# First quads of a target-attention kernel: two transposed in a row, one copy split over two engines, and layer 1's second quad moved ahead of the rest of the setup

## The diff under test

In SyncE's queue the load of quad 0 now goes out ahead of the projection weights. TensorE runs two identity products rather than four before the first transpose, transposes quads 0 and 1 in a row, and then does the target's matmuls. VectorE copies the first pair of quad 0 and ScalarE the second, with a semaphore of its own. ScalarE copies quad 1 ahead of `UA`. Layer 1 of quad 1 now comes before the transpose of quad 2 and the setup of layer 2; ScalarE copies quad 2 after its tanh of quad 0's hidden units and quad 3 after that of quad 1's; VectorE adds the targets to quad 1's hidden units ahead of the layer 2 weights. After the first group nothing is changed.

```diff
--- before.py
+++ after.py
@@ -176,6 +176,7 @@
         s_aset = sem("scalar_setup")
         s_lifted = sem("quad_transposed_by_tensor")
         s_copied = sem("quad_copied_by_scalar")
+        s_half = sem("second_pair_copied_by_scalar")
         s_x1 = sem("quad_transposed")
         s_x2 = sem("products_written")
         s_l1a = sem("layer1_first_units_done")
@@ -269,8 +270,8 @@
         @block.sync
         def _(sp):
             sp.dma_start(tgt_sb[:, :, :], tgt_v).then_inc(s_tgt, 16)
+            load_first(sp, 0)
             sp.dma_start(proj_t2[:, :, :], proj_w[0:D, :].unsqueeze(1).to_broadcast([D, 2, D])).then_inc(s_proj, 16)
-            load_first(sp, 0)
             sp.dma_start(w1_sb[0:D, :, :], w1.rearrange("(n d) h -> d n h", d=D)).then_inc(s_w1, 16)
             for u in range(1, FIRST):
                 load_first(sp, u)
@@ -321,9 +322,11 @@
                 act.wait_ge(s_lifted, u + 1)
                 nc.scalar.activation(quad_columns(u), lifted_columns(u), ACT.Copy).then_inc(s_copied, 1)
 
+            act.wait_ge(s_lifted, 1)
+            nc.scalar.activation(quad_columns(0)[:, 1, :, :], lifted_columns(0)[:, 1, :, :], ACT.Copy).then_inc(s_half, 1)
+            copy_quad(1)
             act.wait_ge(s_pset, U_MM)
             nc.scalar.activation(UA[:, :], pL2[0], ACT.Copy).then_inc(s_aset, 1)
-            copy_quad(1)
             nc.scalar.activation(UB[:, :], pL2[1], ACT.Copy).then_inc(s_aset, 1)
             act.wait_ge(s_pset, B1_MM)
             nc.scalar.activation(b1_2[:, :], pB[:, 240:242], ACT.Copy, scale=0.5).then_inc(s_aset, 1)
@@ -334,7 +337,6 @@
                                      bias=b1_2[half, 0:1])
             nc.scalar.activation(VB[:, :], pB[:, 208:208 + NGRP], ACT.Identity, scale=0.5, bias=b1_2[:, 1:2])\
               .then_inc(s_aset, 1)
-            copy_quad(2)
 
             def first_units(u):
                 act.wait_ge(s_za, u + 1)
@@ -388,7 +390,7 @@
                 if n < NGRP:
                     first_units(2 * n)
                 if n == 0:
-                    copy_quad(3)
+                    copy_quad(2)
                 c = block_of_last_group(n - L3_LAG)
                 if c is not None and c < NBLK - 2:
                     copy_rows(c)
@@ -397,6 +399,8 @@
                         second_layer(4 * g + j)
                 if n < NGRP:
                     first_units(2 * n + 1)
+                if n == 0:
+                    copy_quad(3)
             copy_rows(NBLK - 2)
             copy_rows(NBLK - 1)
             exponentials(NBLK - 2)
@@ -487,6 +491,7 @@
 
                 if u == 0:
                     pe.wait_ge(s_x1, x1_count(0))
+                    pe.wait_ge(s_half, 1)
                 else:
                     pe.wait_ge(s_x2, 2 * u + 2)
                     pe.wait_ge(s_za, u)
@@ -557,10 +562,10 @@
                                                ident[:, :])
                 last.then_inc(s_st, 1)
 
-            warm(4, pL2[2])
+            warm(2, pL2[2])
             lift_quad(0)
+            lift_quad(1)
             setup_targets()
-            lift_quad(1)
             def add_products(c, part):
 
 
@@ -602,9 +607,6 @@
                 if n == 0:
                     setup_biases()
                     setup_layer1_bias()
-                    pe.wait_ge(s_aset, UB_SET)
-                    lift_quad(2)
-                    setup_layer2()
                 g = n - L2_LAG
                 c = block_of_last_group(n - ST_LAG)
                 if c is not None:
@@ -616,6 +618,9 @@
                 if n < NGRP:
                     layer1_first(2 * n + 1)
                 if n == 0:
+                    pe.wait_ge(s_aset, UB_SET)
+                    lift_quad(2)
+                    setup_layer2()
                     pe.wait_ge(s_copied, 1)
                     lift_quad(3)
                 c = block_of_last_group(n - L3_LAG)
@@ -737,6 +742,8 @@
                 else:
                     dve.wait_ge(s_x1, x1_count(u))
                 for p in (2 * u, 2 * u + 1):
+                    if p == 1:
+                        dve.wait_ge(s_half, 1)
                     if p >= NX:
                         dve.wait_ge(s_l1b, (p - NX) // 4 + 1)
                     nc.vector.scalar_tensor_tensor(out=X2[p % NX][:, :], in0=pT[:, :], scalar=P_pair[:, p:p + 1],
@@ -766,7 +773,7 @@
                                                ALU.add)
             last.then_inc(s_vset, 1)
             dve.wait_ge(s_lifted, 1)
-            nc.vector.tensor_copy(quad_columns(0), lifted_columns(0)).then_inc(s_x1, 1)
+            nc.vector.tensor_copy(quad_columns(0)[:, 0, :, :], lifted_columns(0)[:, 0, :, :]).then_inc(s_x1, 1)
             dve.wait_ge(s_aset, P_SET)
             products(0)
             products(1)
@@ -890,11 +897,10 @@
                 if 0 < n < NGRP:
                     targets_first(2 * n)
                 if n == 0:
+                    targets_first(1)
                     layer2_weights()
                 if n + 1 < NGRP:
                     products(2 * n + 2)
-                if n == 0:
-                    targets_first(1)
                 if 0 < n and n + 1 < NGRP:
                     transpose_quad(2 * n + 3)
                 if n == NGRP - 1:
```

## The program it belongs to

```python
tgt = concat([target_emb broadcast to (B, S, D), pos_emb], -1) @ proj_w + proj_b
din = concatenate([tgt, sequence_emb, tgt - sequence_emb, tgt * sequence_emb], axis=-1)
h = sigmoid(din @ w1 + b1)          # 256 -> 80
h = sigmoid(h @ w2 + b2)            # 80 -> 40
score = (h @ w3 + b3)[..., 0]       # 40 -> 1
score = where(mask == 0, -1e9, score)
attn = softmax(score, axis=-1)
return einsum('bs,bsd->bd', attn, sequence_emb)
```

## The kernel as it stood

| what | value |
|---|---|
| median time of the kernel before | 269.57 us |
| the profiled execution's own time | 271.29 us |
| its span in the trace | 269.5 us |
| TensorE busy (PE) | 261.3 us, 97% of the span |
| VectorE busy (DVE) | 221.2 us, 82% |
| GpSimd busy (POOL) | 199.2 us, 74% |
| ScalarE busy (ACT) | 160.3 us, 59% |
| share of TensorE in the chain that ended last | 94% |

### One profiled run, no edit

One profiled execution on the slowest core, in us unless ns is written; L12 is line 12 of the kernel. 1 busy time (PEld: TensorE's weight loads), 2 busy tenths in 40 slices (PEclk: granted clock), 3 DMA queues, 4 the chain that ended last, 5 costly groups with the idle time before them and its releaser, 6 DMA issues.

```text
span 269.5 us, 5801 instructions
## 1 busy us (share of the span) xinstructions
PE 261.3 (97%) x2242; PEld 87.7 (33%) x2242; DVE 221.2 (82%) x314; ACT 160.3 (59%) x270; POOL 199.2 (74%) x138
## 2 busy tenths in 40 slices
PE   7999999999999999999999999999999999999883
PEld 5753223322322332323233223223323332332252
DVE  1568999699698896996996996988969969956694
ACT  2374665764774775586567647747655855677611
POOL 8410000099899899899898998998998998979470
PEclk9999999999999999999999999999999999999999
DMA  5989999999998998999989999999989999720401
GB/s 125 277 143 162 159 149 169 144 327 169 176 337 133 158 340 128 166 340 154 199 281 166 191 304 143 234 253 165 270 200 171 258 221 292 280 98 2 155 1 22
DMA packets 201427, 51.62 MB, mean 192 GB/s; under 512 B 192648, under 2 KB 195256, under 8 KB 201400
## 3 DMA queue, kind: packets, MB, share of 16 engines
q1 hardware_dynamic: 200336, 51.13, 85.8%
q10 hardware_dynamic: 680, 0.08, 0.2%
q0 software_dynamic: 384, 0.04, 0.1%
HBM read 51.11 MB, written 0.13 MB: 190 GB/s over the span
## 4 chain that ended last, share of the span: by engine, by line
PE 94%; DVE 2%; ACT 1%; issue 1%; POOL 0%; POOLq 0%; ACTq 0%
PE pA L499 34%; PE pB L511 17%; PE pL L528 16%; PE pL L535 10%; PE pB L549 8%; PE pL L556 2%; PE pL L577 1%; PE pA L414 1%; PE pL L437 1%; PE pL L414 1%; PE pT L425 1%; ACT G L354 1%; DVE mix_v L818 1%; PE pA L437 0%; PE pL L549 0%
## 5 line engine op out<-in xcount | busy, mean ns | idle before, releaser
L713 POOL TENSOR_TENSOR mix<-mix 128x520 f32<-128x520 f32 (+5 forms) x48 | 95.7, 1994 | 4.5
L345 ACT ACTIVATE HidA<-HidA,VA 128x512 f32<-128x512 f32 x100 | 67.0, 724 | 24.0 <-DVE HidA L871 24.0
L702 POOL TENSOR_TENSOR mix<-seq_sb,E 128x4096 f32<-128x4096 f32 (+2 forms) x12 | 76.2, 6351 | 4.9 <-ACT E L377 4.8
L354 ACT ACTIVATE G<-pL,bias 128x512 f32<-128x512 f32 x100 | 60.6, 688 | 28.8 <-PE pL L535 28.8
L742 DVE SCALAR_TENSOR_TENSOR X<-pT,P_pair,X 128x512 f32<-128x512 f32 x100 | 69.7, 738 | 1.3 <-ACT X L322 1.2
L871 DVE TENSOR_TENSOR HidA<-pA,UA 128x1024 f32<-128x1024 f32 x50 | 59.9, 1197 | 3.0 <-PE pA L499 2.6
L732 DVE STREAM_TRANSPOSE X<-squares 128x1024 f32<-128x1024 f32 x46 | 56.8, 1234 | 0.0
L499 PE MATMUL pA<-X,w_seq 64*64 64x512 f32 x400 | 53.3, 603 | 0.1
L499 PE MATMUL pA<-X,w_sb 64*64 64x512 f32 x400 | 51.9, 589 | 0.0
L511 PE MATMUL pB<-X,wB 128*32 128x512 f32 x400 | 48.1, 598 | 0.0
L528 PE MATMUL pL<-HidA,w2A 64*64 64x512 f32 x400 | 47.5, 590 | 0.0
(11 more groups left out here) (135 smaller groups left out, 146.0 us busy)
## 6 DMA issues: line engine op xcount, KB each, us to landing
squares<-in_L_rec_sequence_emb SPq DMA_DIRECT2D x92, 256.0 KB, 4.9
seq_sb<-in_L_rec_sequence_emb SPq DMA_DIRECT2D x11, 2048.0 KB, 9.7
seq_sb<-in_L_rec_sequence_emb SPq DMA_DIRECT2D x4, 512.0 KB, 7.5
seq_sb<-in_L_rec_sequence_emb SPq DMA_DIRECT2D x1, 1024.0 KB, 5.3
mask_i<-in_r_mask SPq DMA_DIRECT2D x1, 400.0 KB, 5.9
tgt_sb<-in_L_rec_target_emb SPq DMA_DIRECT2D x1, 128.0 KB, 2.3
out_dram<-result SPq DMA_DIRECT2D x1, 128.0 KB, 2.0
w_sb<-in_L_rec_w ACTq DMA_DIRECT2D x1, 80.0 KB, 5.4
```

The lines of the kernel that those rows point to most:

```text
L345: last = nc.scalar.activation(h, h, ACT.Tanh, scale=0.5, bias=VA[:, 4 * u + i:4 * u + i + 1])
L354: nc.scalar.activation(G[p % NG][:, :], pL2[p % 4][:, :], ACT.Tanh, scale=0.5, bias=bias2[:, 0:1])\
L702: nc.gpsimd.tensor_tensor(mix[:, 0:k, 0:n, 0:D], seq_sb[c % RING][:, 0:k, 0:n, :], e[:, 0:k, 1:n + 1].unsqueeze(3).to_broadcast([P, k, n, ...
L713: nc.gpsimd.tensor_tensor(mix[:, 0:k, 0:n, :], mix[:, 0:k, 0:n, :], mix[:, 0:k, n:2 * n, :], ALU.add)\
```

## Timing with the edit

The edit cost 1.6% of the run time.

The changed kernel took 274.33 us (four runs, 273.44 to 274.75), the kernel before 269.48 us (four runs, 269.34 to 271.52). The ratio is 1.0158, with a 95% interval from 1.0102 to 1.0214. The profiled runs took 274.75 us (span 272.9 us) and 271.29 us (span 269.5 us). So the traces show 3.4 us of the 4.85 us between the medians; most other runs of the kernel before were 1.5 to 1.9 us shorter than the one that was profiled.

A forecast was written before the change was run, and what follows sets the result against it. TensorE, 97% busy, was taken to bound the kernel. Terms: -1.0 + 1.1 - 0.15, about zero, plus 0.3 us for slow TensorE, giving 269.8 us, between 268.7 and 271.3 us.

The forecast's parts named there:

- the projection would start near 6.0 us: Start of kernel: projection weights behind quad 0's 512 KB, so the projection starts near 6.0 us rather than 4.89 us, 1.1 us lost.
- Two identity products fewer: 1.0 us saved: TensorE before the first transpose: four identity products took 2.08 us; dropping two takes 1.0 us out of its stream.
- A new gap may keep TensorE slow: TensorE near 5 us: the new gap may keep it slow for longer; 0.3 us added for that.
- strongest way to a slower kernel: After the new gap: both transposes in a row and the target's matmuls at slow pace, some 1.5 us more, 271.4 us.
- The moved setup steps keep 0.15 us: Layer 2's setup: the 0.42 us gap behind the hidden units' bias goes; about 0.15 us is kept, as VectorE gates.
- VectorE gates the second group: Second group: VectorE's quad 3 products waited for ScalarE's copy until 22.95 us; its sum ending at 27.2 us releases TensorE.

## Review

### Why the prediction was wrong

It said 269.8 us, between 268.7 and 271.3 us; measured were 274.33 us against 269.48 us.

**The main cause is the order of two loads.** The change issues the 512 KB of quad 0 (the first four positions) ahead of the 32 KB of projection weights, which TensorE needs first. With that order put back alone, the kernel took 271.14 us, 3.2 of the 4.85 us less, and its interval doesn't tell it from the kernel before (ratio 0.9988 to 1.0086); with that order alone put into the kernel before, it took 275.78 us (ratio 1.0173 to 1.0262). The rest of the change is not needed for the loss. It may have a smaller part in it: with the loads in their old order and the two removed identity products back as well, the kernel took 271.76 us, some 0.6% more than the kernel before (ratio 1.0035 to 1.0091).

**The step that failed: "the projection would start near 6.0 us".** The prediction saw that the projection weights would stand behind quad 0, and allowed 1.1 us. It took quad 0's old 4.4 us from issue to landing, shifted it by the earlier issue, and put the weights right behind. Quad 0 took 5.8 us, the weights landed 6.1 us after their issue, and the matmul started at 8.01 us rather than 4.89 us: 3.1 us, nearly three times the allowance. A time to landing that was measured with other loads in flight did not carry over.

**The step that was missing: the other queue.** ScalarE's queue loads the position table in packets of a few bytes, and behind it half of the layer 1 weights. Before, 385 of its packets went through from 2.2 to 4.2 us, while SyncE's queue took 44% of the time of the DMA engines; now quad 0 is under way at that time (82%), 151 packets went through, and VectorE got these weights at 13.86 us rather than 8.02 us. The prediction didn't look at that queue. With the order of the loads undone and this half alone held back to the same time, by issuing it on SyncE's queue behind the first four quads, the kernel took 276.21 us, so a half this late can carry the loss without the projection's help. With the order of the loads alone put into the kernel before, the half was in time (8.78 us), with as few as 181 packets in the same 2 us, and the late projection, with the slow clock after it, did the same. So the few packets alone don't make the half late. Where it was late, in the changed kernel and in the same kernel with its wait filled, ScalarE's issue of it took 3.75 and 3.92 us rather than 1.6 to 1.9 us; what made the issue long is not shown.

In the changed kernel the two paths end close to each other, TensorE's at 15.06 us and VectorE's at 15.34 us; with TensorE's made 1.3 us shorter, by filling its wait with identity products, the span stayed at 272.9 us. How much falls to each of them in an average run isn't settled.

**"Two identity products fewer: 1.0 us saved" did not come.** These are matmuls that only keep TensorE busy. In the first microseconds TensorE is at its slow pace (a pass of 512 columns takes 1.0 us rather than 0.6 us; the granted clock still reads 1.00 there). With the loads in their old order and two products fewer, the transposes of quads 0 and 1 started 0.9 us earlier and took 1.92 and 1.91 us rather than 1.52 and 1.09 us, and layer 1 started at 13.95 us against 13.26 us. With four products again it started at 13.23 us. That the missing products made the transposes slow is not shown: with two products as well, and the half of the layer 1 weights held back, TensorE was at its fast pace from 4.85 us on and a quad's transposes took 1.04 us. The medians give the products no worth either (271.14 us with two, 271.76 us with four).

**"A new gap may keep TensorE slow", 0.3 us, is not borne out as the reason.** In the changed kernel the two quads' transposes took 1.92 and 1.40 us, 0.7 us more than before in sum. But with the loads in their old order there was no gap, and they took 1.92 and 1.91 us. What the traces do show is a clock that falls after a wait: 0.50 from 9 to 15 us after a wait of 2.43 us (the order of the loads alone, in the kernel before), and 0.50 from 12 to 17 us in a wait of 4.38 us and after it (the half of the layer 1 weights held back). The Trainium skill, page "TensorE: Matmul & The Clock Gate", section "What's actually happening", says that the array's clock is gated to one of two levels by how busy TensorE has been; the 0.50 and 1.00 of these rows agree. The prediction named this gap as its strongest way to a slower kernel, at 271.4 us, just outside its own range, and built it on a gap of 1.1 us where there were 3 us. The late half of the weights was not among its ways.

**"The moved setup steps keep 0.15 us" is not shown.** With the loads in their old order and four identity products, the wait of 0.42 us for the bias of the hidden units was gone, two waits of 0.24 and 0.21 us for VectorE's sums had come in its place, and the layer 1 step that began at 27.36 us began at 27.30 us: 0.06 us in one pair of traces, while the median of this kernel lay above that of the kernel before. The waits for VectorE's sums fit what the prediction said, that VectorE gates the second group.

**Open.** The traces show 3.4 us of the 4.85 us between the medians. The rest is there because the profiled run of the kernel before took 271.29 us, 1.8 us above its median, and that of the changed kernel 0.4 us above its own; what sets such runs apart no trace shows. Nor is it shown which part of the rest of the change costs the 0.6%.

### What to carry to other kernels

The order of loads at the start of a kernel is a schedule of its own: put a large transfer behind the small ones that gate the first matmuls, and look at every queue that has packets under way, not only at the queue that is edited. Issue a large load earlier only if something waited for it (here quad 0 had landed 3 us before it was read). Before counting filler products on TensorE as a plain saving, look at how fast the matmuls behind them run, in more than one trace.

### What the runs showed that was not expected

- 32 KB that landed in 2.7 us took 6.1 us with 512 KB in front of them in the same queue, and quad 0 itself, issued 0.8 us earlier, took 5.8 us rather than 4.4 us and landed at 7.0 us rather than 6.4 us: issued earlier, it came later. With the same early issue, but the position table last in ScalarE's queue, it took 4.5 us.
- ScalarE's issue of its half of the weights took 3.75 us in the changed kernel (1.64 us before), and the load of its function table began at 5.40 us rather than 3.29 us. Nothing waited for the function table; but the issue was long in just those two traces in which this half landed near 13.8 us from ScalarE's queue.
- In the kernel with the order alone the granted clock fell to 0.50 once more, from 22.5 to 25.5 us, though TensorE had been idle for only 0.42 us of the 2 us from 20 us on.
